# Softmax's division of 128x512 tiles on ACT in place of DVE, in an attention and mixture-of-experts layer

### What does this kernel compute?

```python
qkv = jnp.einsum('bsd,od->bso', x, w_qkv).reshape(B, S, 3 * H, D)   # B 4, S 512, 16 heads of 128, float32
q, k = _apply_rope(q, cos, sin), _apply_rope(k, cos, sin)
logits = jnp.einsum('bqhd,bkhd->bhqk', q, k) * scale
attn = jax.nn.softmax(logits.astype(jnp.float32), axis=-1)
out = jnp.einsum('bhqk,bkhd->bqhd', attn, v).reshape(B, S, H * D)
x = _layernorm(x + jnp.einsum('bso,do->bsd', out, w_out))
x = _layernorm(x + ffn(x))     # ffn: a mixture of 32 experts and a shared one
```

### Which lines change?

ACT gets the division, as a copy with a scale per row, at four places of its slot. DVE loses it, and its reciprocals move to where they stand in the diff.

```diff
@@ ACT
+            def normalise(base, n, i):
+                act.wait_ge(inverted, base * QT + (n * QT + i + 1))
+                nc.scalar.activation(prob[n % 2][:, i, :], prob[n % 2][:, i, :], ACT.Copy,
+                                     scale=inv_sum[:, n % 2, i:i + 1]).then_inc(normed, 1)
...
             def slot(base, s):
...
+                if mixing:
+                    normalise(base, s - 1, 3)
                 if scoring:
                     exp(base, s, 0)
                 if there(base, s - 2):
...
                     split_pT(base, s - 1, 0)
                 if scoring:
                     exp(base, s, 1)
+                    normalise(base, s, 0)
                 if mixing:
                     split_pT(base, s - 1, 1)
                 if projecting:
                     swap_qk(base, s + 2, 0)
                 if scoring:
                     exp(base, s, 2)
+                    normalise(base, s, 1)
                 if mixing:
                     split_pT(base, s - 1, 2)
                 if projecting:
                     swap_qk(base, s + 2, 1)
                 if there(base, v_head):
                     split_v(base, v_head, v_half)
+                if scoring:
+                    normalise(base, s, 2)
                 if mixing:
                     split_pT(base, s - 1, 3)
@@ DVE
-            def normalise(base, n, i):
-                dve.wait_ge(inverted, base * QT + (n * QT + i + 1))
-                nc.vector.tensor_scalar(prob[n % 2][:, i, :], prob[n % 2][:, i, :], inv_sum[:, n % 2, i:i + 1], None,
-                                        ALU.mult).then_inc(normed, 1)
...
                 if scoring:
                     row_max(base, s, 0)
-                if mixing:
-                    normalise(base, s - 1, 3)
                 if there(base, s + 1) and s > 0:
                     split_qk(base, s + 1)
...
                     split_pT(base, s - 1, 1)
                 if scoring:
-                    normalise(base, s, 0)
+                    invert(base, s, 1)
                 if there(base, y_head):
                     add_y(base, y_head, y_half)
-                if scoring:
-                    invert(base, s, 1)
                 if s % PER_PAIR == 2 and there(base, s - 2):
                     split_wo(base, s - 2)
-                if scoring:
-                    invert(base, s, 2)
-                    normalise(base, s, 1)
                 if mixing:
                     split_pT(base, s - 1, 2)
                 if scoring:
-                    normalise(base, s, 2)
+                    invert(base, s, 2)
                     row_max(base, s, 3)
```

### Where does the old version spend its time?

How to read it: one execution, slowest core, us unless ns; L and a number is a source line. 1 busy time by engine, 2 the same in 40 slices (tenths; PEclk the granted TensorE clock), 3 DMA queues, 4 the chain that set the end, 5 groups by cost and what they waited for, 6 DMA issues and landing times.

```text
span 1115.3 us, 15845 instructions
## 1 busy us (share of the span) xinstructions
PE 990.5 (89%) x5260; PEld 787.4 (71%) x5260; DVE 895.8 (80%) x1645; ACT 608.8 (55%) x1166; POOL 574.0 (51%) x274
## 2 busy tenths in 40 slices
PE   3899999999999999999999999999999989798650
PEld 2677787788778887887788878877888768664330
DVE  4899888988898889888988898889888868831215
ACT  3555666566656665666566656665666555221213
POOL 4466556555656555655655565556555510162533
PEclk9999999999999999999999999999999998898875
DMA  5041000000000000000000000000000008048527
GB/s 206 1 172 41 11 1 10 19 9 0 10 19 9 0 9 19 9 0 9 19 9 0 9 19 9 0 9 0 0 0 0 1 27 283 10 136 229 154 29 229
DMA packets 23341, 48.18 MB, mean 43 GB/s; under 512 B 4113, under 2 KB 14353, under 8 KB 22801
## 3 DMA queue, kind: packets, MB, share of 16 engines
q1 hardware_dynamic: 20240, 43.37, 11.8%
q0 software_dynamic: 3072, 4.46, 2.2%
HBM read 36.94 MB, written 10.88 MB: 43 GB/s over the span
## 4 chain that ended last, share of the span: by engine, by line
PE 49%; DVE 31%; DMA 8%; ACT 5%; issue 5%; POOL 1%; SPq 0%; ACTq 0%; DVEq 0%; POOLq 0%
DVE prob L869 11%; PE ps_s L385 11%; PE ps_t L395 8%; PE ps_qk L335 8%; DMA sums<-ey,add_row 7%; PE ps_o L406 7%; PE ps_vy L352 7%; PE ps_vy L374 7%; DVE pT_lo L873 4%; DVE v_lo L873 4%; DVE neg_max L860 3%; ACT v_hi L695 3%; DVE inv_sum L865 1%; POOL xg L1309 1%; DMA acc<-in_xT 1%
## 5 line engine op out<-in xcount | busy, mean ns | idle before, releaser
L1235 POOL TENSOR_TENSOR qk_rot<-qk_rot,rope 128x1024 f32<-128x1024 f32 x62 | 150.5, 2427 | 244.9 <-ACT qk_rot L689 244.9
L669 ACT ACTIVATE prob<-ps_s,neg_max 128x512 f32<-128x512 f32 x256 | 177.3, 693 | 134.1 <-DVE neg_max L860 133.4
L869 DVE TENSOR_SCALAR prob<-prob,inv_sum 128x512 f32<-128x512 f32 x256 | 224.4, 877 | 0.1
L680 ACT CAST pT_hi<-ps_t 128x512 fp32r<-128x512 f32 x256 | 150.8, 589 | 86.0 <-PE ps_t L395 44.8
L1231 POOL TENSOR_TENSOR qk_lo<-qk_rot,qk_hi 128x1024 fp32r<-128x1024 f32 x62 | 149.9, 2417 | 79.3 <-DVE qk_hi L891 79.3
L873 DVE TENSOR_TENSOR pT_lo<-ps_t,pT_hi 128x512 fp32r<-128x512 f32 x256 | 174.2, 681 | 13.7 <-ACT pT_hi L680 13.4
L860 DVE TENSOR_REDUCE neg_max<-ps_s 128x1 f32<-128x512 f32 x256 | 174.9, 684 | 11.7 <-PE ps_s L385 11.6
L395 PE MATMUL ps_t<-consts,prob 128*128 128x128 f32 x1024 | 156.8, 276 | 22.4 <-DVE prob L869 21.4
L395 PEld LDWEIGHTS ps_t<-consts,prob 128*128 128x128 f32 x1024 | 120.3, 140 | 68.2 <-DVE prob L869 43.8
L1237 POOL TENSOR_TENSOR qk_rot<-qk_rot,qk_cos 128x1024 f32<-128x1024 f32 x62 | 149.2, 2406 | 4.9
L406 PE MATMUL ps_o<-pT_hi,v_lo 128*128 128x512 f32 x256 | 113.6, 444 | 11.4 <-DVE pT_lo L873 11.1
(11 more groups left out here) (200 smaller groups left out, 2038.5 us busy)
## 6 DMA issues: line engine op xcount, KB each, us to landing
wgu<-in_wgu SPq DMA_DIRECT2D x12, 704.0 KB
wd<-in_wd SPq DMA_DIRECT2D x16, 352.0 KB
sums<-x SPq DMA_DIRECT2D x3, 1408.0 KB, 9.8
wqk_raw<-in_wqk SPq DMA_DIRECT2D x8, 512.0 KB, 3.3
routed<-sums SPq DMA_DIRECT2D x16, 256.0 KB, 5.9
acc<-in_wgu SPq DMA_DIRECT2D x4, 704.0 KB
acc<-in_xT SPq DMA_DIRECT2D x4, 512.0 KB, 10.5
wv_raw<-in_wv SPq DMA_DIRECT2D x8, 256.0 KB, 2.6
```

The lines of the kernel that those rows point to most:

```text
L669: nc.scalar.activation(prob[n % 2][:, i, :], ps_s[i % 2][:], ACT.Exp, bias=neg_max[:, n % 2, i:i + 1], accum_out=row_sum[:, n % 2, i:i + 1 ...
L680: nc.scalar.copy(pT[j % 2][0][:], ps_t[j % 2][:]).then_inc(pT_hi, 1)
L869: nc.vector.tensor_scalar(prob[n % 2][:, i, :], prob[n % 2][:, i, :], inv_sum[:, n % 2, i:i + 1], None, ALU.mult).then_inc(normed, 1)
L1235: nc.gpsimd.tensor_tensor(qk_rot[:], qk_rot[:], rope[:, 1], ALU.mult).then_inc(qk_sined, 1)
```

### What were the times without the change?

| what | before |
|---|---|
| time, median of 3 runs | 1119.9 us (1117.96 to 1120.22) |
| span of the profiled execution | 1115.3 us |
| busy over the span: PE, DVE, ACT, POOL | 89%, 80%, 55%, 51% |
| busy from 500 to 900 us: PE, DVE, ACT, POOL | 383.45, 355.77, 246.68, 226.18 us of 400 |
| granted TensorE clock from 500 to 900 us | 1.00 |
| the division, L869, on DVE | 256 of 877 ns, 224.4 us |
| the exponential, L669, on ACT | 256 of 693 ns, and a readout of the sum after each |

### Did it help?

The edit cost 4.7% of the run time.

The changed kernel takes 1170.12 us (1166.55 to 1172.11, 4 runs) against 1118.93 us: ratio 1.0466, 95% interval 1.0437 to 1.0496, so 51 us slower. The spans of the profiled executions differ alike: 1164.6 and 1115.3 us. The granted TensorE clock from 500 to 900 us is 1.00 in both.

A forecast was written before the change was run, and what follows sets the result against it. A loop through DVE, ACT and GpSimd, about 14.7 us a slot against 13.5, was to set the pace: some 61 slots growing 1.2 us each, 73 us, a little less for early slack, giving 1190 us, range 1162 to 1212.

The forecast's parts named there:

- The loop: DVE's split of q and k, ACT's divisions to second swap, GpSimd's rotated sum: about 14.7 us per slot, against 13.5 before.
- Its legs: Parts of the loop: DVE 4.3 us to the reciprocal's end, ACT 5.2 to the second swap's end, GpSimd 5.2.
- The same loop in the kernel before: Loop without the two divisions, third maximum and reciprocal ahead of them: near 12.5 us, so it doesn't bind before the change.
- The growth by 1.2 us in each of some 61 slots: Some 61 slots were to grow by 1.2 us each, 73 us in all, with TensorE waiting for DVE and ACT.
- the period of 13.5 us: Time from one first transpose of a head's probabilities to the next before the change, with TensorE said to set the pace.
- the 1.75 us: Time of the fourth division before the change, read as a wait on the chain ahead of TensorE's transposes.
- GpSimd slightly quicker without DVE's divisions beside it: In the loop's sum: GpSimd was to run slightly faster once DVE's divisions were gone; no separate size given.
- the strongest way to the other side: GpSimd's two products shrink until the loop closes under TensorE's 13.5 us: about 1100 us; faster by over 0.2% given 0.08.
- The fourth division off TensorE's path: Ahead of the transposes: the change removes the 1.75 us wait, as ACT's fourth division can follow its reciprocal at once.
- The bound on what taking DVE's divisions away could gain: Gain from the fourth division following its reciprocal on ACT: at most some 0.6 us a slot, the share of TensorE's idle time.

### Why was the prediction right in direction and range, and what it mis-sized?

The forecast was 1190 us, in a range of 1162 to 1212; the kernel took 1170, 51 us more than before where some 71 had been forecast.

The main cause: ACT runs in order, and the division of the first of a head's four score tiles (row 0) was put ahead of the cast of the second transposed tile and of the swaps of q and k, where it waits 1.62 us a slot for a reciprocal of DVE. So DVE's cast of q and k, ACT's second swap and GpSimd's product and sum form a loop that takes 14.55 us, more than the 13.4 us that a usual slot took before. Moving the division of row 1 alone behind that loop brought the kernel from 1170 to 1133 us; shortening GpSimd's product by 1.11 us (its half for k left out) shortened the slot by 1.09; and with all divisions in ACT's idle gaps it took 1067 us.

- The loop, forecast at 14.7 us. Right: measured 14.55. Its legs were forecast at 4.3 (DVE), 5.2 (ACT) and 5.2 us (GpSimd with its handover), and measured 4.28, 5.14 and 4.88 plus 0.2.
- The same loop in the kernel before, without the divisions, put near 12.5 us. Not measured, so how much slack it had stays open. DVE's cast of q and k shows no wait for GpSimd there, where the changed kernel has 1.9 us in each slot; but GpSimd held up DVE one instruction earlier, in the fourth division, which in that slot took 1.82 us in place of 0.48 and ended 0.28 us after GpSimd's sum.
- The growth by 1.2 us in each of some 61 slots, 73 us in all. This step missed, in size: the growth was 51 us. Seven slots of eight did grow by 1.2 us on average; but the forecast took the period of 13.5 us from a single slot and held it for all. One slot in eight took 16.77 us before, and 14.55 after. Per eight slots the sum rose from 110.5 to 116.8 us, 0.78 us a slot and not 1.2. The seven long slots gave back 2.2 us each, where the forecast charged 1.2: 7 x 3.4 = 24 us, about the 22 us by which the 73 were too many.
- Why those slots were long: in them DVE's divisions met instructions of GpSimd, and took 2.0 to 2.3 us in place of 0.47. With the divisions of these heads alone moved to ACT, the kernel before took 1099 us in place of 1118. So the change did remove a real cost, worth some 19 us, and lost more by the loop. The Trainium skill, "SBUF — State Buffer", section "Who interferes with whom", says that DVE's `tensor_scalar`, which the division is, can, when its operands allow, enter modes that take the port pair it shares with GpSimd, and that whichever issues first holds the pair for its whole instruction while the other is blocked. The trace agrees: a division that started at 549.83, inside a GpSimd instruction that ran from 549.10 to 551.55, ended at 551.83. The forecast had not seen that the usual slots pay too: of the 64 fourth divisions 54 start inside GpSimd's sum, and the 1.75 us that it read as the division's place on the chain ahead of the transposes are mostly such a block.
- GpSimd slightly quicker without DVE's divisions beside it: hardly, its product 2427 to 2413 ns and its sum 2406 to 2396 ns. So the strongest way to the other side, these two shrinking until the loop falls below TensorE's time, did not come about; it was mostly the divisions that were held up, not GpSimd.
- The fourth division off TensorE's path: right. TensorE's wait for it, 16.5 us between 100 and 900 us, is gone; but a wait of 50.6 us for a transposed tile that ACT casts too late stands in its place. The bound on what taking DVE's divisions away could gain, 0.6 us a slot from TensorE's idle share, was too low: with the divisions in ACT's gaps TensorE has no wait from 100 to 800 us, and eight slots take 103.4 us in place of 110.5, 0.9 us less each.

ACT's higher load was not the cause: with the divisions in its idle gaps, in the kernel of 1067 us, it was busy for 584 of 700 us, against 508 in the changed kernel. The Trainium skill, "Perfetto Trace Analysis", section "Optimizing Scalar/DVE Operations", says that moving work from a saturated DVE to ScalarE may make sense. Here DVE was busy for 89% of the time from 500 to 900 us, and place alone decided what the move did: 1170 us with the first division ahead of both swaps, 1067 us with the divisions in the gaps.

### What carries over to other kernels?

When an instruction moves to an engine that runs in order, list what stands behind it there and what it waits for, and add up every loop that returns to it one slot later; a loop can bind while no engine in it is busy for more than three quarters of the time (here GpSimd 53%, DVE 64% and ACT 72% from 500 to 900 us). Put it into a gap of that engine whose end is set by something else. And take the period before from a whole turn of the pattern, not from one slot: the slot that differs can hold the largest cost that the change removes.

### What did the runs show that was not expected?

A blocked instruction can show as a long one, not as idle time. Of DVE's 256 divisions in the kernel before, the 84 that started inside an instruction of GpSimd took 0.75 to 2.61 us, and each ended 0.28 to 0.29 us after it; the other 172 took 0.47 to 0.49 us. So the mean of 877 ns hid two kinds, and some 102 of the 224.4 us that DVE spent on them were such blocks. On ACT a division took 709 to 731 ns in all 256 cases, and the next instruction started some 0.6 us after it had started.
